# Attention block with depthwise convolution: the rotation of the next query moved one to two score tiles earlier on three engines

## Chip, core and metric

One Trainium2 chip, one core. The metric is the device time of one execution in microseconds (us), as the median of several runs.

## What is computed

The reference, cut to what matters (8 images of 32x32 positions, so L = 1024; 768 channels; 12 heads of 64):

```python
x = _gn(x)                                   # group norm, 32 groups
q = x @ wq.T + bq
k = (x @ wk.T + bk) * scaling
v = x @ wv.T + bv
lepe = conv_5x5_depthwise(v, lepe_w) + lepe_b
theta_shift(x, sin, cos) = x * cos + rotate_every_two(x) * sin
qr, kr = theta_shift(qh, sin, cos), theta_shift(kh, sin, cos)
qk = einsum('bnld,bnmd->bnlm', qr, kr) + mask
out = einsum('bnlm,bnmd->bnld', softmax(qk), vr)
result = x_in + (out + lepe) @ wo.T + bo
```

`rotate_every_two` swaps the two lanes of each pair and negates one of them.

## The kernel before

The channels lie on partitions. A **unit** is one image b and one pair of heads j (128 channels), 8 x 6 = 48 units, numbered t. The six units of an image are followed by its output projection (`after`). The function `step` of each engine writes out one unit; the first unit of an image, the four middle ones (a loop) and the last one (`last=True`) are written out apart. Below, the five units of an image that are not its last are called its **front units**; there are 40 of them.

Within a unit each engine runs through **tiles** i = 0 to 15 of the scores, one tile being 128 queries of one head against all 1024 keys (and a few places more, i = 16 to 20, for what trails behind). For tile i:

- TensorE: `scores(i)` (L739) into `ps`, then `transposes(i - 2)` of the probabilities (L747) into `pt`, then a part of the product with the values (`values`, L757, and L765 for the reciprocals), then a share of the projections of the next unit (`project`, L704). The table SHARE says how many matmuls each tile takes.
- VectorE: adds the mask and takes the minimum of the negated scores (L914, here "the minimum"), which `prob` needs.
- ScalarE: copies the transposed probabilities of tile i - 2 out of PSUM (`turned_out`, L610, into `p_turned`), then the exponential of tile i (L643, into `prob`).

`transposes(i)` waits for the exponential of tile i (s_exp) and for the copy of tile i - 1 (s_ev). Each engine runs its instructions strictly in the order in which they are written. There is one `pt` buffer, and two buffers of `ps`, `prob` and the mask.

Between the tiles stands the side work, in places given by numbers:

- The 25 taps of the convolution. VectorE does 11 itself (`taps`, L877 and L880), with both inputs in SBUF. ScalarE multiplies the other 14 (`tap_products`, L624, two buffers of `tap`), and GpSimd adds them up, k = 1 to 14 (L544). Product n needs the add n - 2 done.
- The rotation of the next unit's k (n = 0) and q (n = 1). ScalarE copies the projection out of PSUM (L576), SyncE swaps lanes with two DMAs into `kq_swap` (`swap`, L432), GpSimd multiplies by the sine (`rotate_sin`, L516), VectorE by the cosine (`rotate_cos`, L836) and adds both (`rotate_sum`, L841), ScalarE rounds to fp16 (`rotated_high`, L582), VectorE takes the rest (`rotated_low`, L845). After the last scores of the unit SyncE copies the halves into the operands of the next unit (`stack_k`, `stack_q`).

Before the change q's steps stand at these places of a front unit: `swap` at i = 10 of SyncE; `rotate_sin` ahead of add k = 10; `rotate_cos`, `rotate_sum`, `rotated_low` at i = 12, 13, 15 of VectorE; `rotated_high` at i = 14 of ScalarE.

Of the kernel before, what the change touches and what calls it, by code (L numbers as in the profile page):

```python
# [319 lines left out]
def main(nc, g, xt, mask, gavg_in, out, w_scr):  # L320
# [3 lines left out]
    with ExitStack() as ctx:  # L324
# [186 lines left out]
        @block.gpsimd  # L511
        def _(pool):
            def rotate_sin(p, n):

                pool.wait_ge(s_swap[n], p * 32 + 32)
                nc.gpsimd.tensor_tensor(kq_swap[:, n, :], kq_swap[:, n, :], sin_sb[:], ALU.mult).then_inc(s_rsin, 1)  # L516

            pool.wait_ge(s_ready, 4)
            for n in range(2):
                rotate_sin(0, n)  # L520

            def step(t, b, j, jn, first, last):

                if not first:
                    pool.wait_ge(s_othi, t + FREE)
                    nc.gpsimd.tensor_tensor(o_split[:, j - 1, 1, :], dw_all[:], o_split[:, j - 1, 0, :],  # L526
                                            ALU.subtract).then_inc(s_otlo, 1)
                for k in range(1, POOL_TAPS + 1):
                    if last and k == 2:
                        for c in range(NT):  # L530
                            g.apply(pool, b + 1, c)
                    for n in range(2):
                        if k == (10 if last else 5 + 5 * n) and not (last and n == 1):
                            rotate_sin(t + 1, n)
                    n = k if k < DW_AT else k - 1
                    if k == DW_AT:
                        pool.wait_ge(s_dw, t * DVE_TAPS + DVE_TAPS)
                    else:
                        pool.wait_ge(s_mul, t * POOL_TAPS + (n + 1))
                    if k == 1:  # L540
                        pool.wait_ge(s_otlo, t + FREE)
                    else:
                        pool.wait_ge(s_add, t * POOL_TAPS + (k - 1) + FREE)
                    nc.gpsimd.tensor_tensor(dw_all[:], tap[:, 0] if k == 1 else dw_all[:],  # L544
                                            dw[:] if k == DW_AT else tap[:, n % 2], ALU.add).then_inc(s_add, 1)
                if last:
                    rotate_sin(t + 1, 1)

            def after(b):

                for a in range(2 * NT):
                    pool.wait_ge(s_res, b * 2 * NT + (a + 1) + FREE)
                    pool.sem_inc(s_gate[1], 1)
                    pool.dma_start(out[b, :, a // 2, a % 2 * HALF:(a % 2 + 1) * HALF],
                                   out_sb[:, a % 2, :]).then_inc(s_store[a % 2], 16)
                    if a > 0:
                        pool.wait_ge(s_store[(a - 1) % 2], b * 16 * NT + 16 * ((a - 1) // 2 + 1))
                        pool.sem_inc(s_stored, 1)
                pool.wait_ge(s_store[1], b * 16 * NT + 16 * NT)
                pool.sem_inc(s_stored, 1)  # L560

            steps(pool, step, after)

        @block.scalar
        def _(act):
            act.wait_ge(s_ready, 4)

            def own_biases(p, jn):
                nc.scalar.activation(biases[:], pbias[:, jn, :], ACT.Copy).then_inc(s_bias, 1)
                act.wait_ge(s_bias, p + 1)  # L570
# [34 lines left out]
            def step(t, b, j, jn, first, last):  # L605
                def turned_out(i):
                    act.wait_ge(s_t, t * NQ + (i + 1) + FREE)
                    if i % NG == 0:
                        act.wait_ge(s_pv, t * NG + max(i // NG - 1, 0) + FREE)
                    nc.scalar.activation(p_turned[:, i // NG % 2, i % 2, :, i // 2 % 2 * P:(i // 2 % 2 + 1) * P],  # L610
                                         pt[:].rearrange("p a (k q) -> p (a k) q", q=P), ACT.Copy).then_inc(s_ev, 1)

                def inverse_out(g):
                    act.wait_ge(s_pv, t * NG + (g + 1) + FREE)
                    nc.scalar.activation(inv_sb[:], pv[:, 1, :], ACT.Copy).then_inc(s_inv, 1)

                def tap_products(k):
                    r, c = k // KS, k % KS
                    if k == 0:
                        act.wait_ge(s_cols, t + 1)  # L620
                        act.wait_ge(s_vpad, t + 1)

                    act.wait_ge(s_add, t * POOL_TAPS + (max(k - 2, 1) if k > 1 else 0) + FREE)
                    nc.scalar.activation(tap[:, k % 2].rearrange("p (r c) -> p r c", c=SIDE),  # L624
                                         v_pad[:, r:r + SIDE, c:c + SIDE], ACT.Identity, scale=dw_cols[:, k:k + 1],
                                         bias=dw_cols[:, COL_LB:COL_LB + 1] if k == 0 else 0.0).then_inc(s_mul, 1)

                def output_high(p, k):

                    act.wait_ge(s_ota, p + 1 + FREE)  # L630
                    nc.scalar.activation(o_split[:, k, 0, :], dw_all[:], ACT.Copy).then_inc(s_othi, 1)  # L631

                ends = GROUP_END_LAST if last else GROUP_END
                own_biases(t + 1, jn)
                for i in range(NQ + 5):
                    if i in INVERSE_AT:
                        inverse_out(INVERSE_AT[i])
                    if LAG <= i < NQ + LAG:
                        turned_out(i - LAG)
                    if i < NQ:  # L640
                        act.wait_ge(s_min, t * NQ + (i + 1) + FREE)
                        act.wait_ge(s_t, t * NQ + max(i - NPROB + 1, 0) + FREE)
                        nc.scalar.activation(prob[:, i % NPROB, :], ps[:, i % 2].rearrange("p a n -> p (a n)"), ACT.Exp, scale=-1.0,  # L643
                                             bias=neg_max[:, i:i + 1], accum_out=rowsum[:, i:i + 1]).then_inc(s_exp, 1)
                    for a in ends:
                        if i == ends[a]:
                            copy_out(t + 1, a)
                    for n in range(1 if last else 2):
                        if i == (18 if last else 9 + 5 * n):
                            rotated_high(t + 1, n)  # L650
                    if i == 2 and not first:
                        output_high(t - 1, j - 1)
                    if i < 2:
                        tap_products(i)
                    elif last:
                        for k in {4: (2,), 8: (3,), 9: (4,), 10: (5,), 11: (6,), 12: (7,), 13: (8, 9), 14: (10,),
                                  15: (11,), 16: (12,), 17: (13,)}.get(i, ()):
                            tap_products(k)
                    elif 4 <= i < POOL_TAPS:
                        tap_products(i - 2)  # L660
                    elif i in (16, 17):
                        tap_products(POOL_TAPS - 18 + i)
                    if last and i == 2:
                        g.root(act, b + 1)
                    if last:
                        for c in {4: (0,), 5: (1, 2), 6: (3, 4), 7: (5,)}.get(i, ()):
                            g.high(act, b + 1, c)
                if last:
                    copy_out(t + 1, 4)
                    output_high(t, j)  # L670
                    copy_out(t + 1, 5)
                value_out(t + 1)
                if last:
                    rotated_high(t + 1, 1)
                act.wait_ge(s_dw, t * DVE_TAPS + DVE_TAPS)
                act.wait_ge(s_pev, t * 6 + 12)
                act.wait_ge(s_mul, t * POOL_TAPS + POOL_TAPS)
                pad(t)
# [143 lines left out]
        def _(dve):  # L822
# [36 lines left out]
            def step(t, b, j, jn, first, last):  # L859
# [46 lines left out]
                for i in range(NQ + 5):  # L906
# [23 lines left out]
                            g.low(dve, b + 1, c)  # L930
                        taps({2: 1, 3: 1, 4: 1, 9: 2, 10: 1, 11: 1, 12: 1, 13: 1, 14: 1, 15: 1}.get(i, 0))
                    else:
                        taps({2: 1, 3: 1, 4: 1, 5: 1, 6: 1, 9: 1, 11: 1, 14: 1, 16: 2, 17: 1}.get(i, 0))
                        if i == 17:
                            dve.wait_ge(s_xs[0], b * 16 * (NT - 1) + j * 16 + 16)
                            if first:
# [3 lines left out]
                                dve.wait_ge(s_xs[1], b * 16 + 16)  # L940
                                g.stats(dve, NT - 1, out_sb[:].rearrange("p a n -> p (a n)"))
                    for n in range(1 if last else 2):
                        if i == (16 if last else 7 + 5 * n):
                            rotate_cos(t + 1, n)
                        if i == (17 if last else 8 + 5 * n):
                            rotate_sum(t + 1, n)
                        if i == (19 if last else 10 + 5 * n):
                            rotated_low(t + 1, n)
                if last:
                    output_sum(t, j)  # L950
# [54 lines left out]
```

## Time and profile before

| what | value |
|---|---|
| median of 3 runs | 4145.11 us (4145.0 to 4145.99) |
| the profiled execution, its own time | 4142.06 us |
| its span in the trace | 4140.4 us |
| mean granted TensorE clock | 0.987 |
| TensorE busy | 94% of the span |
| VectorE busy | 76% |
| ScalarE busy | 72% |
| GpSimd busy | 54% |

Busy shares are means over 40 front units, 8 last units and 8 output projections. Where TensorE is this busy, the time is read best from the places where it is not: each idle stretch of TensorE and what ended it. In the timeline a row gives the start, the length, the engine, the line, the operation with its output and inputs, the count, and in brackets the idle time of that engine just before it with what ended it. An instruction's shown end overlaps the start of the next by about 0.1 us.

### The profile page before, as it was taken

To read this page: it belongs to the slowest core of one execution; us is meant where nothing else is said; L and a number is where in the kernel's file an instruction comes from. 1 tells how busy PE (TensorE), PEld (TensorE's weight loads), DVE (VectorE), ACT (ScalarE), POOL (GpSimd) and SP (SyncE) were. 2 spreads that over 40 slices of the span, in tenths; PEclk is the share of its full clock that TensorE was granted. 3 is DMA by queue.
4 is the path that set the end of the run, shared out by engine and by line. 5 is a ranking of instruction groups with operands and counts; after the bars stand their busy time and mean duration, and the time that the engine had idled before them with its cause. 6 is when DMAs were issued, how large, how long until landed. Compare 5 with 4: busy or idle time off the path is not lost.

```text
span 4140.4 us, 75237 instructions
## 1 busy us (share of the span) xinstructions
PE 3871.4 (94%) x24632; PEld 2257.3 (55%) x24632; DVE 3160.7 (76%) x3300; ACT 2962.0 (72%) x3947; POOL 2245.6 (54%) x972
## 2 busy tenths in 40 slices
PE   3999999999999999999899998999999999999998
PEld 1555545555455554555545555555545555555554
DVE  4788848888488884988758886688866888578883
ACT  3787848788487874888757876578756878478783
POOL 2565635655365663656535665456554666456553
PEclk9999999999999999999999999999999999999999
DMA  7555545555455545555455554555635555355553
GB/s 271 193 172 182 185 139 188 169 177 190 145 174 177 179 162 169 178 174 172 167 170 172 183 174 154 176 183 171 197 131 176 184 174 203 122 193 172 181 186 110
DMA packets 223008, 721.89 MB, mean 174 GB/s; under 512 B 31168, under 2 KB 31424, under 8 KB 218560
## 3 DMA queue, kind: packets, MB, share of 16 engines
q1 hardware_dynamic: 213952, 684.41, 50.5%
q0 software_dynamic: 8832, 34.61, 2.1%
q8 instruction: 127, 2.08, 0.2%
q14 instruction: 97, 0.79, 0.1%
HBM read 555.84 MB, written 34.60 MB: 143 GB/s over the span
## 4 chain that ended last, share of the span: by engine, by line
PE 65%; issue 10%; DMA 6%; ACT 6%; DVE 6%; POOL 4%; DVEq 0%; SPq 0%; ACTq 0%; POOLq 0%
PE pj L704 22%; PE ps L739 11%; PE pv L757 11%; PE pt L747 10%; PE ps L813 9%; DMA mask_sb<-mask_in 6%; POOL dw_all L544 4%; DVE kq L836 3%; ACT p_turned L610 2%; DVE ps L914 2%; PE pv L765 1%; PE ps L716 1%; ACT kq_hi L582 1%; ACT prob L643 1%; DVE neg_max L914 1%
## 5 line engine op out<-in xcount | busy, mean ns | idle before, releaser
L544 POOL TENSOR_TENSOR dw_all<-dw_all,tap 128x1024 f32<-128x1024 f32 x576 | 1443.7, 2506 | 890.2 <-ACT tap L624 879.9
L704 PE MATMUL pj<-xraw,w_sb 128*128 128x512 f16 x5292 | 1278.2, 382 | 56.8 <-DMA w_sb<-w_scr 40.3
L914 DVE CUSTOM_DVE_ANT_0 ps<-ps,mask_sb 128x1024 f32<-128x1024 f32 x768 | 940.3, 1224 | 367.7 <-PE ps L739 314.9
L880 DVE SCALAR_TENSOR_TENSOR dw<-v_pad,dw_cols,dw 128x1024 f32<-128x1024 f32 x480 | 1080.0, 2250 | 1.7
L610 ACT ACTIVATE p_turned<-pt 128x1024 f32<-128x1024 f32 x768 | 785.9, 1023 | 305.9 <-PE pt L747 304.2
L643 ACT ACTIVATE prob<-ps,neg_max 128x1024 f32<-128x1024 f32 x768 | 855.3, 1114 | 200.5 <-DVE neg_max L914 199.6
L747 PE MATMUL pt<-ident,prob 128*128 128x128 f32 x6144 | 810.0, 276 | 92.5 <-ACT p_turned L610 92.5
L747 PEld LDWEIGHTS pt<-ident,prob 128*128 128x128 f32 x6144 | 725.7, 143 | 258.7 <-issue 124.9
L704 PEld LDWEIGHTS pj<-xraw,w_sb 128*128 128x128 f16 x5292 | 489.1, 98 | 645.4 <-issue 155.7
L757 PE MATMUL pv<-p_turned,v_nat 128*64 128x256 f32 x6144 | 780.3, 391 | 28.6 <-ACT p_turned L610 28.6
L624 ACT ACTIVATE tap<-v_pad,dw_cols 128x1024 f32<-128x1024 f32 x672 | 788.2, 1174 | 22.1 <-POOL dw_all L544 21.1
L757 PEld LDWEIGHTS pv<-p_turned,v_nat 128*64 128x64 f32 x6144 | 406.8, 138 | 279.0 <-issue 113.5
L739 PE MATMUL ps<-k_hihi,q_stack 128*128 128x512 f16 x1536 | 462.6, 383 | 46.6 <-ACT prob L643 21.4
L739 PE MATMUL ps<-k_lolo,q_stack 128*128 128x512 f16 x1536 | 462.2, 383 | 0.0
L813 PE MATMUL ps<-o_split,wo_sb 128*128 128x512 f16 x1728 | 374.3, 379 | 0.0
L516 POOL TENSOR_TENSOR kq_swap<-kq_swap,sin_sb 128x1024 f32<-128x1024 f32 x98 | 324.5, 3311 | 45.8 <-DMA kq_swap<-kq 45.8
L526 POOL TENSOR_TENSOR o_split<-dw_all,o_split 128x1024 f32 (+1 forms) x40 | 85.2, 2129 | 400.2 <-ACT o_split L631 400.2
L841 DVE TENSOR_TENSOR kq<-kq,kq_swap 128x1024 f32<-128x1024 f32 x98 | 272.1, 2776 | 35.9 <-POOL kq_swap L516 35.6
L813 PEld LDWEIGHTS ps<-o_split,wo_sb 128*128 128x128 f16 x1728 | 169.1, 98 | 202.1
L964 DVE TENSOR_TENSOR out_sb<-out_sb,x_res 128x512 f32<-128x512 f32 x96 | 66.5, 692 | 273.6 <-ACT out_sb L685 273.6
L739 PEld LDWEIGHTS ps<-k_hihi,q_stack 128*128 128x128 f16 x1536 | 144.4, 99 | 226.0 <-issue 48.8
L685 ACT ACTIVATE out_sb<-ps,cols 128x512 f32<-128x512 f32 x96 | 65.8, 685 | 271.6 <-PE ps L813 271.6
(70 smaller groups left out, 2767.7 us busy)
## 6 DMA issues: line engine op xcount, KB each, us to landing
mask_sb<-mask_in SPq DMA_DIRECT2D x768, 512.0 KB, 3.3
kq_swap<-kq SPq DMA_DIRECT2D x196, 256.0 KB, 2.4
w_sb<-w_scr SPq DMA_DIRECT2D x50, 768.0 KB, 4.4
xraw<-xt_in SPq DMA_DIRECT2D x18, 1536.0 KB, 8.8
k_hihi<-kq_hi SPq DMA_DIRECT2D x196, 128.0 KB, 2.3
k_lolo<-kq_lo SPq DMA_DIRECT2D x196, 128.0 KB, 2.4
x_res<-xt_in SPq DMA_DIRECT2D x96, 256.0 KB, 2.9
out_t<-out_sb POOLq DMA_DIRECT2D x96, 256.0 KB, 3.0
```

What stands on the lines that cost most here:

```text
L516: nc.gpsimd.tensor_tensor(kq_swap[:, n, :], kq_swap[:, n, :], sin_sb[:], ALU.mult).then_inc(s_rsin, 1)
L544: nc.gpsimd.tensor_tensor(dw_all[:], tap[:, 0] if k == 1 else dw_all[:], dw[:] if k == DW_AT else tap[:, n % 2], ALU.add).then_inc(s_add, 1)
L610: nc.scalar.activation(p_turned[:, i // NG % 2, i % 2, :, i // 2 % 2 * P:(i // 2 % 2 + 1) * P], pt[:].rearrange("p a (k q) -> p (a k) q", ...
L624: nc.scalar.activation(tap[:, k % 2].rearrange("p (r c) -> p r c", c=SIDE), v_pad[:, r:r + SIDE, c:c + SIDE], ACT.Identity, scale=dw_cols[ ...
L643: nc.scalar.activation(prob[:, i % NPROB, :], ps[:, i % 2].rearrange("p a n -> p (a n)"), ACT.Exp, scale=-1.0, bias=neg_max[:, i:i + 1], a ...
L704: mm = nc.tensor.matmul(pj[:], w_sb[:, n, k, s, :], xn[:, k, m, h * HALF:(h + 1) * HALF], start=(y == 0), stop=(y == PER - 1))
L739: mm = nc.tensor.matmul(ps[:, i % 2, n, :], q_stack[:, h, q * P:(q + 1) * P], k_part[:, h, n * HALF:(n + 1) * HALF], start=(s == 0), stop= ...
L747: mm = nc.tensor.transpose(pt[:, k // 4, k % 4 * P:(k % 4 + 1) * P], prob[:, i % NPROB, k * P:(k + 1) * P], ident[:])
L757: nc.tensor.matmul(pv[h * HD:(h + 1) * HD, 0, :], v_nat[:, k, h, :], p_turned[:, g % 2, h, k, :], start=(k == 0), stop=(k == NK - 1))
L813: mm = nc.tensor.matmul(ps[:, m % 2, h, :], wo_sb[:, k, s, m * P:(m + 1) * P], o_split[:, k, r, h * HALF:(h + 1) * HALF], start=(k == 0 an ...
L880: ins = nc.vector.scalar_tensor_tensor(image, src, dw_cols[:, w:w + 1], image, ALU.mult, ALU.add)
L914: nc.vector.tensor_tensor_reduce(out=ps[:, i % 2].rearrange("p a n -> p (a n)"), in0=ps[:, i % 2].rearrange("p a n -> p (a n)"), in1=mask_ ...
```

## The change

The rotation of q in the front units moves up. On GpSimd its sine product goes ahead of add k = 8 instead of k = 10. On VectorE `rotate_cos`, `rotate_sum` and `rotated_low` go from i = 12, 13, 15 to 11, 12, 14, and the taps of i = 11 and 14 go to 13 and 15. On ScalarE `rotated_high` goes from i = 14 to 13. The rotation of k (n = 0), the last units, SyncE and TensorE stay as they are. No instruction is added or removed.

```diff
@@ GpSimd, step
-                        if k == (10 if last else 5 + 5 * n) and not (last and n == 1):
+                        if k == (10 if last else 5 + 3 * n) and not (last and n == 1):
                             rotate_sin(t + 1, n)
@@ ScalarE, step
-                        if i == (18 if last else 9 + 5 * n):
+                        if i == (18 if last else 9 + 4 * n):
                             rotated_high(t + 1, n)
@@ VectorE, step
-                        taps({2: 1, 3: 1, 4: 1, 5: 1, 6: 1, 9: 1, 11: 1, 14: 1, 16: 2, 17: 1}.get(i, 0))
+                        taps({2: 1, 3: 1, 4: 1, 5: 1, 6: 1, 9: 1, 13: 1, 15: 1, 16: 2, 17: 1}.get(i, 0))
...
-                        if i == (16 if last else 7 + 5 * n):
+                        if i == (16 if last else 7 + 4 * n):
                             rotate_cos(t + 1, n)
-                        if i == (17 if last else 8 + 5 * n):
+                        if i == (17 if last else 8 + 4 * n):
                             rotate_sum(t + 1, n)
-                        if i == (19 if last else 10 + 5 * n):
+                        if i == (19 if last else 10 + 4 * n):
                             rotated_low(t + 1, n)
```

VectorE before, in a front unit, from what follows the minimum of tile 13 to what follows that of tile 14 (L891 is the scaling of an attention result, L841 the sum of the rotation, L914 the minimum of tile 14, L880 a tap):

```order
L890 REGISTER_ALU
L891 TENSOR_TENSOR o_split<-pv,inv_sb 128x256
L839 REGISTER_ALU
L841 TENSOR_TENSOR kq<-kq,kq_swap 128x1024
L910 REGISTER_ALU
L912 REGISTER_ALU
L914 ISA ps,neg_max<-ps,mask_sb 128x1024
L914 ISA neg_max 128x1
L879 REGISTER_ALU
L880 SCALAR_TENSOR_TENSOR dw<-v_pad,dw_cols,dw 128x1024
```

VectorE after the change, at the same place:

```order
L890 REGISTER_ALU
L891 TENSOR_TENSOR o_split<-pv,inv_sb 128x256
L879 REGISTER_ALU
L880 SCALAR_TENSOR_TENSOR dw<-v_pad,dw_cols,dw 128x1024
L910 REGISTER_ALU
L912 REGISTER_ALU
L914 ISA ps,neg_max<-ps,mask_sb 128x1024
L914 ISA neg_max 128x1
L845 TENSOR_TENSOR kq_lo<-kq,kq_hi 128x1024
```

The sum that stood ahead of the minimum of tile 14 has given its place to a tap, and the tap behind it to `rotated_low` (L845).

ScalarE, in a front unit, from the exponential of tile 13 to that of tile 14 and behind it, before (L624 is the product of tap 11, L610 the copy of tile 12, L582 the rounding of q):

```order
L643 ACTIVATE prob,rowsum<-ps,neg_max 128x1024
L623 REGISTER_ALU
L624 ACTIVATE tap<-v_pad,dw_cols 128x1024
L610 ACTIVATE p_turned<-pt 128x8x128
L641 REGISTER_ALU
L643 ACTIVATE prob,rowsum<-ps,neg_max 128x1024
L581 REGISTER_ALU
L582 ACTIVATE kq_hi<-kq 128x1024
```

and after:

```order
L643 ACTIVATE prob,rowsum<-ps,neg_max 128x1024
L581 REGISTER_ALU
L582 ACTIVATE kq_hi<-kq 128x1024
L623 REGISTER_ALU
L624 ACTIVATE tap<-v_pad,dw_cols 128x1024
L610 ACTIVATE p_turned<-pt 128x8x128
L641 REGISTER_ALU
L643 ACTIVATE prob,rowsum<-ps,neg_max 128x1024
```

The rounding stands now ahead of the tap product and of the copy of tile 12, where it stood behind the exponential of tile 14.

GpSimd, as a difference, in a front unit from add 7 on (L544 the adds, L516 the sine product of q):

```order
 L544 TENSOR_TENSOR dw_all<-dw_all,tap 128x1024
+L516 TENSOR_TENSOR kq_swap<-kq_swap,sin_sb 128x1024
 L539 REGISTER_ALU
 L544 TENSOR_TENSOR dw_all<-dw_all,tap 128x1024
 L539 REGISTER_ALU
 L544 TENSOR_TENSOR dw_all<-dw_all,tap 128x1024
-L516 TENSOR_TENSOR kq_swap<-kq_swap,sin_sb 128x1024
```

The sine product has moved past two adds.

## Rows read from the trace of the kernel before

**Rows 1.** The page, its head and the busy time of TensorE.

```profile
span 4140.4 us, 75237 instructions
...
PE 3871.4 (94%) x24632; PEld 2257.3 (55%) x24632; DVE 3160.7 (76%) x3300; ACT 2962.0 (72%) x3947; POOL 2245.6 (54%) x972
```

**Rows 2.** Waits, the longest of TensorE: us in total, times, longest.

```profile
PE pt L747 <- ACT p_turned L610: 92.5, 57, 2.0
```

**Rows 3.** Busy time by stretch, one middle unit: length, busy by engine, granted clock, DMA.

```profile
1187.93:1260.24 72.31, 70.29 (x470) 42.09 (x468) 62.83 (x63) 58.05 (x79) 43.91 (x18) 1.00 0.54 177
```

**Rows 4.** Timeline of TensorE, its long wait in the first and last front unit.

```profile
169.90 1.06 PE L747 MATMUL pt<-ident,prob 128*128 128x128 f32 x8 [1.69 <-ACT p_turned L610]
...
3979.07 1.07 PE L747 MATMUL pt<-ident,prob 128*128 128x128 f32 x8 [1.69 <-ACT p_turned L610]
```

**Rows 5.** Timeline of TensorE, the same unit as rows 3, tiles 15 and 16.

```profile
1244.57 1.04 PE L747 MATMUL pt<-ident,prob 128*128 128x128 f32 x8
1245.54 1.52 PE L757 MATMUL pv<-p_turned,v_nat 128*64 128x256 f32 x12
1248.75 1.06 PE L747 MATMUL pt<-ident,prob 128*128 128x128 f32 x8 [1.69 <-ACT p_turned L610]
...
1252.07 1.04 PE L747 MATMUL pt<-ident,prob 128*128 128x128 f32 x8
```

**Rows 6.** Timeline of ScalarE, the same unit, tiles 13 to 15.

```profile
1241.33 1.19 ACT L624 ACTIVATE tap<-v_pad,dw_cols 128x1024 f32<-128x1024 f32 x1
1242.41 1.03 ACT L610 ACTIVATE p_turned<-pt 128x1024 f32<-128x1024 f32 x1
1245.54 1.11 ACT L643 ACTIVATE prob<-ps,neg_max 128x1024 f32<-128x1024 f32 x1 [2.10 <-DVE neg_max L914]
...
1246.64 1.05 ACT L582 ACTIVATE kq_hi<-kq 128x1024 f16<-128x1024 f32 x1
1247.59 1.01 ACT L610 ACTIVATE p_turned<-pt 128x1024 f32<-128x1024 f32 x1
```

**Rows 7.** Timeline of VectorE, the same unit, tiles 10 to 15.

```profile
1227.58 3.22 DVE L845 TENSOR_TENSOR kq_lo<-kq,kq_hi 128x1024 f16<-128x1024 f32 x1
...
1231.87 2.24 DVE L880 SCALAR_TENSOR_TENSOR dw<-v_pad,dw_cols,dw 128x1024 f32<-128x1024 f32 x1
...
1235.69 2.99 DVE L836 TENSOR_TENSOR kq<-kq,cos_sb 128x1024 f32<-128x1024 f32 x1
...
1241.00 3.31 DVE L841 TENSOR_TENSOR kq<-kq,kq_swap 128x1024 f32<-128x1024 f32 x1 [0.77 <-POOL kq_swap L516]
1244.23 1.22 DVE L914 CUSTOM_DVE_ANT_0 ps<-ps,mask_sb 128x1024 f32<-128x1024 f32 x1
...
1248.67 1.22 DVE L845 TENSOR_TENSOR kq_lo<-kq,kq_hi 128x1024 f16<-128x1024 f32 x1
```

**Rows 8.** Timeline of GpSimd, the same unit: adds 7 and 8, sine, adds 10 and 11.

```profile
1227.36 2.36 POOL L544 TENSOR_TENSOR dw_all<-dw_all,tap 128x1024 f32<-128x1024 f32 x1 [1.93 <-ACT tap L624]
1230.44 2.59 POOL L544 TENSOR_TENSOR dw_all<-dw_all,tap 128x1024 f32<-128x1024 f32 x1 [0.72 <-ACT tap L624]
...
1237.55 3.35 POOL L516 TENSOR_TENSOR kq_swap<-kq_swap,sin_sb 128x1024 f32<-128x1024 f32 x1
1240.85 5.67 POOL L544 TENSOR_TENSOR dw_all<-dw_all,tap 128x1024 f32<-128x1024 f32 x2
```

**Rows 9.** Tile kq_swap, whole run: sine product (ns min/median/max) and landing of its DMAs.

```profile
L516 POOL TENSOR_TENSOR kq_swap<-kq_swap,sin_sb x98: 2340/3346/3414, 84.9 to 4073.6; 128x1024 f32<-128x1024 f32 x98
...
DMA to landing us min/median/max: 2.2/2.4/5.7
```

**Rows 10.** Timeline of SyncE's queue, the same unit: q's two swap DMAs.

```profile
1221.94 1.11 SPq L432 DMA_DIRECT2D kq_swap<-kq  x2
```

**Rows 11.** Busy time by stretch: a last unit, output projection and next first unit, twice.

```profile
1979.66:2195.28 215.62, 199.11 (x1190) 111.71 (x1190) 135.79 (x159) 134.01 (x179) 102.10 (x52) 0.97 0.49 163
...
3490.55:3701.29 210.74, 195.06 (x1190) 109.41 (x1190) 138.83 (x159) 133.70 (x179) 103.08 (x52) 0.99 0.50 167
```

## The prediction

> **What bounds the kernel.** I read the page first: TensorE is busy for 94% of the span of 4140.4 us [rows 1]. So the time can fall only where TensorE stands idle, or where its work gets less, and the change leaves its work alone. The list of waits says for whom it stands idle longest: for ScalarE's copy of the transposed probabilities, 92.5 us in 57 waits [rows 2]. The busy time by stretch shows how a middle unit divides: 72.31 us, of which TensorE is busy 70.29, at the full granted clock (1.00, the 2.4 GHz level); VectorE has 62.83 and is no bound by its sum [rows 3]. Of the 2.02 us missing, the timeline puts 1.69 in one place, ahead of a group of transposes, and it stands there, 1.69 or 1.70 long, in each of the 40 front units, the first and last of them in [rows 4]. 40 x 1.69 = 67.6 us is therefore the most that this place can give; last units have other waits, which the change does not touch.
>
> **Why TensorE waits there.** Followed backward in one unit (all times below are of this unit, I leave out the leading 12 of 12xx). TensorE is done with the values at 47.06 (45.54 + 1.52) and starts the transposes of tile 14 only at 48.75 [rows 5]. They need the copy of tile 13, which ScalarE begins at 47.59 and ends at 48.60, 0.15 before [rows 6]. That copy came late because the exponential of tile 14 did, after 2.10 idle, at 45.54, and the rounding of q stood behind it (46.64 to 47.59). The exponential waited for the minimum of tile 14, started at 44.23, 1.31 earlier [rows 7]. That minimum stood behind the sum of q's rotation, which began at 41.00 after waiting 0.77 for GpSimd's sine product, and took 3.31. The same kind of two-input VectorE instruction takes 1.22 at 48.67 [rows 7]. The other 2.1 us are GpSimd's: its add had started at 40.85, 0.15 before the sum [rows 8], and sum minus 1.22 is 43.1, the end of that add.
>
> **How the two engines share.** Three pairs of rows fit one description. `rotated_low` at 27.58 started behind the add of 27.36 and took 3.22: its last 1.22 began at 29.6, as the add ended (29.72) [rows 7, 8]. The add of 30.44 started before that instruction ended (30.80), and took 2.59 instead of 2.36, with its 2.36 from 30.7 on. The sine product, 2.34 at its shortest, took 3.35 at 37.55 because the cosine product held on until 38.68 [rows 7 to 9]. So whoever starts first finishes, and the other then runs at full pace.
>
> The Trainium skill has this as a rule (SBUF — State Buffer, "Who interferes with whom"): a VectorE instruction with two SBUF inputs and a GpSimd instruction that reads SBUF contend for a shared port pair, the first to issue holds it, the other blocks fully. By that rule the trace agrees with the full 2.1 us above, and the rule speaks against part of this change, as it would put `rotated_low`, ahead of the last minimum, behind an add. By it the saving is 1.55 us per unit; without it (every instruction at its lone length) it would be 1.69.
>
> **The change, step by step.** Nothing is added, so only places count. An "alone" length is 1.22 for VectorE's instructions, 2.36 for GpSimd's.
>
> - *GpSimd's sine product, now behind add 7.* Its data: the swap is issued at 21.94 and 23.05 at the latest [rows 10]; it lands after 2.4, at worst 5.7 [rows 9], so by 28.8. Add 7 ends at 29.72, so it starts at 29.7, blocked until `rotated_low` of k ends (30.7), and ends at 33.0. That is when add 8 ended before (30.44 + 2.59).
> - *VectorE's cosine product, in the place of the tap at 31.87.* It is blocked until 33.0 and ends at 34.1, as that tap did (2.24). No cost; TensorE's scores come later than this anyway.
> - *Add 8* starts at 33.0, blocked by the cosine product to 34.0, and ends at 36.35. ScalarE's product 10 needs it only at about 37.2, which is 0.8 of spare time.
> - *The sum, now at 35.69* (the place of the cosine product): no wait for the sine, blocked to 36.25, ends at 37.5, where the product there ended at 38.68. Add 9 follows until 39.7, add 10 until 42.0.
> - *The tap in the sum's old place.* VectorE is free at 40.23 (41.00 less its 0.77 idle). The tap is blocked by add 10 until 41.9 and ends at 43.1. The minimum of tile 14 starts at 43.0, not 44.23: 1.2 earlier.
> - *ScalarE's rounding, now at 41.33.* The sum is long done. It takes 0.95 (46.64 to 47.59), so product 11 starts at 42.28 and the copy of tile 12 at 43.36 instead of 42.41. It ends at 44.39, plus 0.15 is 44.54; the transposes of tile 13 stand at 44.57 [rows 5, 6]. This is spare by 0.03, the tightest point of the change.
> - *The exponential of tile 14* can start at 43.0 + 1.31 = 44.3, right behind that copy. The rounding no longer stands behind it. So the copy of tile 13 begins as soon as the transposes are out, 44.57 + 1.04 + 0.03 = 45.65, and ends at 46.66. TensorE may go on at 46.81 and arrives at 47.06. **The wait of 1.69 is gone.**
> - *What is late next.* `rotated_low` of q starts behind the minimum of tile 14, at 44.14. Product 11 ends at 42.28 + 1.19, so add 11 starts at 43.55 and holds on until 45.8. `rotated_low` ends at 47.0, and the minimum of tile 15 starts at 46.95. Then 1.31 to its exponential (48.26), 1.10 for that (45.54 to 46.64), 1.01 + 0.15 for the copy of tile 14: the transposes of tile 15 can start at 50.52. TensorE would be there at 47.06 + 3.32 = 50.38 (3.32 is 48.75 to 52.07 [rows 5]). So 0.14 comes back as a wait, and the saving is 52.07 - 50.52 = **1.55 us per front unit**.
>
> The tail of the unit keeps its order on TensorE; the tap moved to tile 15 falls where GpSimd has nothing to add (its add 11 is over by 46, its next waits for product 12), and SyncE's stacking of k is bound by the last scores as before. So the sum is 40 x 1.55 = 62 us. Against the profiled execution: 4142.06 - 62 = 4080. The median of the runs is 3.05 above that execution, so I forecast **4083 us**. Edits with one answer: the k rotation and the last units are unchanged.
>
> Bounds. The tap at 40.23 has both ends in rows: alone it would take 1.22, fully blocked 3.31; 2.9 is worked out above, near the upper. If `rotated_low` ran alone, the 0.14 vanishes (1.69 in all); at 3.3 it ends at 47.4, and the saving is 1.1. The latter end gives 4145 - 44 = 4101, the former 4077.5. Below them lies what batch ends do: a last unit, the output projection and the next first unit take between 210.74 and 215.62 us together, the shortest and longest of seven in this one execution, at granted clocks of 0.99 and 0.97 [rows 11]; as the units before them shorten, they may fall out differently. A shift of all eight by 1 us either way is 8 us.
>
> **The rivals.**
>
> - *All of it.* The locks fall so that `rotated_low` is not held. 1.69 x 40: 4077.5 us. For it: the spare time of 0.25 ahead of tile 14. Against: add 11 starts 0.6 before it.
> - *The wait moves.* The rounding pushes the copy of tile 12 back by 0.95, with 0.03 to spare. If it is later by up to 0.95 more, the transposes of tile 13 wait instead; about 0.45 of that is absorbed before tile 15, the rest is lost. Saving 1.55 - 0.5 = 1.05 per unit: 4103 us. For it: the thin margin. Against: the exponential of tile 13 is already bound by ScalarE's own order.
> - *Slower.* The sine product now stands two adds earlier and waits for the swap's landing with all adds behind it, and ScalarE's product 10 waits for add 8, with the exponential of tile 13 behind it. The spare time is 29.7 - 28.8 at the worst landing, plus 0.8. From a landing at 30.5 on each us is lost, and from 32.1 (9 us behind the issue) the kernel is slower. At 12 us it would be 2.4 x 40 = 96 us more, 4241 us. Against it: no landing over 5.7 in 196 [rows 9].
> - *Nothing.* Something that no row shows puts TensorE's wait elsewhere at its full length: 4145 us.
>
> **Chances.** Forecast 0.62, all of it 0.13, the wait moves 0.17, nothing (or under 8 us) 0.04, slower 0.04. The range of 8 in 10 goes from 4072 (all of it, with batch ends short) to 4102 (the moved wait). 0.2% is 8.3 us, about what a measurement of this kernel can tell from no change; the first three cases lie beyond it: faster 0.92, same 0.04, slower 0.04.
>
> **What would show it.** In a middle unit of the changed trace: a length of about 70.8 us; no idle ahead of the transposes of tile 14, 0.1 to 0.2 ahead of those of tile 15; the sum at about 1.8 us without a wait for GpSimd; the minimum of tile 14 some 4.3 us behind that of tile 13; `rotated_low` of q at 2.9 instead of 1.22. An idle stretch over 0.3 ahead of the transposes of tile 13 would say the wait moved. The forecast is wrong if the unit stays over 72 us, or if GpSimd waits for `kq_swap` in front units.

## The result and the profile after

The changed kernel takes 4105.8 us (median of 6, 4103.47 to 4110.5), against 4144.39 us for the kernel before in the same series (median of 6). The ratio is 0.991, with a 95% interval of 0.9897 to 0.9922: faster by 0.9%. The forecast was 4083 us, with a range of 4072 to 4102. The direction was right, the size was not, and the range missed the result by 4 us.

The profiled execution takes 4106.67 us (before: 4142.06), with a span of 4105.0 us. The list of waits of the changed kernel (us in total, times, longest), the lines that matter, beside [rows 2]:

```profile
DVE ps L914 <- DMA mask_sb<-mask_in: 40.2, 42, 2.0
...
PE pj L161 <- DVE st L147: 34.3, 9, 19.6
...
PE pt L747 <- ACT p_turned L610: 20.8, 16, 2.0
...
PE pj L704 <- ACT kq L576: 16.5, 46, 0.8
```

TensorE's wait for the copies of the transposes fell from 92.5 us in 57 waits to 20.8 in 16: more than the 67.6 us of the front units. And yet the span fell by 35.4 us only. Three lines have grown: VectorE waits for the mask 40.2 us (2.6 before, in 3 waits), TensorE's projection for ScalarE's `kq` copy 16.5 us in 46 waits (9.4 in 12 before), and TensorE for VectorE's statistics 34.3 us (28.0 before).

A middle unit by stretch, from one `v_nat` copy of VectorE to the next (length, busy by engine, clock, DMA):

```profile
1246.35:1317.47 71.12, 70.61 (x470) 41.93 (x468) 62.82 (x63) 57.88 (x80) 45.70 (x18) 1.00 0.55 179
```

It is 71.12 us long, where it was 72.31 [rows 3]: 1.20 less, not 1.55. Of the 40 front units 32 are middle units (the other 8 are the first of their image). All 32 lie between 71.10 and 71.14 us, and between 72.31 and 72.33 in the kernel before.

**The place that was forecast.** TensorE, tiles 15 and 16 and the end of one unit of the changed kernel, then the start of the next unit:

```profile
1232.85 1.04 PE L747 MATMUL pt<-ident,prob 128*128 128x128 f32 x8
1233.81 1.51 PE L757 MATMUL pv<-p_turned,v_nat 128*64 128x256 f32 x12
1235.26 1.09 PE L747 MATMUL pt<-ident,prob 128*128 128x128 f32 x8
...
1237.73 1.04 PE L704 MATMUL pj<-xraw,w_sb 128*128 128x512 f16 x4
1238.76 1.06 PE L747 MATMUL pt<-ident,prob 128*128 128x128 f32 x8
...
1241.01 3.67 PE L757 MATMUL pv<-p_turned,v_nat 128*64 128x256 f32 x32 [0.33 <-ACT p_turned L610]
...
1252.45 1.04 PE L747 MATMUL pt<-ident,prob 128*128 128x128 f32 x8
1253.68 1.68 PE L704 MATMUL pj<-xraw,w_sb 128*128 128x512 f16 x7 [0.19 <-ACT kq L576]
```

The 1.69 ahead of the transposes of tile 14 (1235.26) is gone. From those of tile 13 to those of tile 15 TensorE takes 5.91 (38.76 - 32.85), where it took 7.50 (52.07 - 44.57 [rows 5]): 1.59 less. The small wait left ahead of tile 15 has no bracket, because a matmul's shown end is later than its successor can start. A group of four projection matmuls is shown as 1.04 long, but a group that waits for nothing starts 0.88 after its start. So the wait can be read from the starts: four projection matmuls, then transposes, are 1.03 apart here (37.73 to 38.76), and were 0.88 (51.19 to 52.07 in the trace of before). That is 0.15, the forecast said 0.14.

VectorE in the same unit, with the start of the next:

```profile
1228.41 3.11 DVE L880 SCALAR_TENSOR_TENSOR dw<-v_pad,dw_cols,dw 128x1024 f32<-128x1024 f32 x1
1231.44 1.22 DVE L914 CUSTOM_DVE_ANT_0 ps<-ps,mask_sb 128x1024 f32<-128x1024 f32 x1
1232.58 0.14 DVE L914 DVE_READ_ACCUMULATOR2_ANT neg_max<- 128x1 f32 x1
1232.58 2.67 DVE L845 TENSOR_TENSOR kq_lo<-kq,kq_hi 128x1024 f16<-128x1024 f32 x1
1235.18 1.22 DVE L914 CUSTOM_DVE_ANT_0 ps<-ps,mask_sb 128x1024 f32<-128x1024 f32 x1
...
1240.55 3.00 DVE L880 SCALAR_TENSOR_TENSOR dw<-v_pad,dw_cols,dw 128x1024 f32<-128x1024 f32 x1
...
1246.35 0.69 DVE L850 COPY v_nat<-ps 128x512 f32<-128x512 f32 x1 [0.24 <-PE ps L716]
1246.96 1.35 DVE L905 COPY dw_cols<-cols 128x30 f32 x1
1248.23 1.22 DVE L914 CUSTOM_DVE_ANT_0 ps<-ps,mask_sb 128x1024 f32<-128x1024 f32 x1
```

Laid over the trace of before at the transposes of tile 13 (11.72 later there), the tap ahead of the minimum of tile 14 takes 3.11 (forecast 2.9), that minimum starts at 43.16 (43.0), `rotated_low` takes 2.67 (2.9) and the minimum of tile 15 starts at 46.90 (46.95).

**The place that was not.** The last rows show it. The copy of the unit's 30 convolution columns, `dw_cols` (L905), takes 1.35 us for 30 elements a partition. In the kernel before, at the same place of the unit:

```profile
1259.64 0.69 DVE L850 COPY v_nat<-ps 128x512 f32<-128x512 f32 x1 [0.24 <-PE ps L716]
1260.24 0.55 DVE L905 COPY dw_cols<-cols 128x30 f32 x1
1260.72 1.22 DVE L914 CUSTOM_DVE_ANT_0 ps<-ps,mask_sb 128x1024 f32<-128x1024 f32 x1
```

GpSimd in the same unit of the changed kernel, its last adds:

```profile
1239.75 6.01 POOL L544 TENSOR_TENSOR dw_all<-dw_all,tap 128x1024 f32<-128x1024 f32 x2 [5.58 <-ACT tap L624]
1245.91 2.36 POOL L544 TENSOR_TENSOR dw_all<-dw_all,dw 128x1024 f32<-128x1024 f32 x1
```

Its last add runs until 1248.27, and the copy ends at 1248.31. Before, that add ran from 1258.39 to 1260.76, and the copy ended at 1260.79. So the copy ends with the add both times; the add now comes 0.8 us later against the unit's end (1.05 ahead of the copy instead of 1.85). Behind the copy stand the minimum of tile 0 and ScalarE's exponential. ScalarE, at the unit's start:

```profile
1249.62 1.11 ACT L643 ACTIVATE prob<-ps,neg_max 128x1024 f32<-128x1024 f32 x1 [2.15 <-DVE neg_max L914]
...
1252.94 0.68 ACT L576 ACTIVATE kq<-pj,biases 128x512 f32<-128x512 f32 x1
```

It waits 2.15 us, its `kq` copy ends at 1253.62, and TensorE's next projection group starts at 1253.68. At the same place in the kernel before nothing is awaited:

```profile
1265.74 1.04 PE L747 MATMUL pt<-ident,prob 128*128 128x128 f32 x8
1266.61 2.11 PE L704 MATMUL pj<-xraw,w_sb 128*128 128x512 f16 x9
```

There the projection starts 0.87 behind the transposes, here 1.23: 0.36 is lost. The unit then adds up. From the copy of its values to the transposes of tile 13 it is 0.37 longer (57.62 against 57.25), from there to those of tile 15 it is 1.59 shorter, and to the next unit's copy 0.02 longer: 1.20, as measured.

This loss is not in all 40 front units. In the first unit of each image an output projection (or the head of the kernel) has gone before, and the `dw_cols` copy takes 0.17 to 0.18 us in both kernels. In the other 32 and in the 8 last units it takes 1.32 to 1.37 us, 0.54 to 0.57 before.

**The last units.** Stretches of last units up to the copy of their values, two of eight, before:

```profile
1476.61:1565.89 89.28, 80.74 (x506) 49.12 (x504) 67.47 (x81) 66.50 (x88) 55.87 (x24) 0.94 0.46 161
...
2483.95:2575.25 91.30, 80.58 (x506) 48.60 (x504) 66.06 (x81) 66.50 (x88) 56.29 (x24) 0.94 0.46 157
```

and after:

```profile
1459.72:1551.42 91.70, 82.38 (x506) 50.08 (x504) 68.24 (x80) 66.55 (x88) 56.69 (x24) 0.93 0.45 158
...
2951.59:3045.17 93.58, 84.07 (x506) 51.06 (x504) 65.92 (x81) 66.41 (x88) 57.51 (x24) 0.91 0.45 155
```

All eight together take 725.97 us before and 739.77 after, 13.8 more. In a last unit TensorE waits for VectorE's statistics right behind the minimum of tile 0, before and after:

```profile
975.09 2.17 PE L161 MATMUL pj<-st,kq 128*128 128x2 f32 x18 [1.04 <-DVE st L147]
```

```profile
965.07 2.14 PE L161 MATMUL pj<-st,kq 128*128 128x2 f32 x14 [1.84 <-DVE st L147]
```

The wait is 0.8 longer by the same copy, 6.4 us in eight units. The rest goes with the granted clock, 0.91 to 0.94 in these stretches instead of 0.94 to 0.98; TensorE is busy for 659.68 us in the eight, with the same 506 matmuls each for which it took 640.21 before. In the unit of the two rows above, the granted clock is 0.50 (the 1.2 GHz level) from 966.2 to 979.8, soon behind the wait; in the kernel before it is 0.50 from 977.2 to 980.6 and from 994.4 to 1001.0.

The sum: the 32 middle units take 2275.91 us instead of 2314.30 (38.4 less), the eight first units with what stands ahead of them (the head of the kernel once, an output projection seven times) 928.60 instead of 939.07 (10.5 less), the eight last units 13.8 more. That is 35.1 of the 35.4 us by which the span fell.

### The profile page after: what moved, and what is told of

Same layout as the page of the kernel before. It is cut to its first block, busy times and chain, and to the rows that moved or that the text cites. A ratio compares the mean times of both kernels' runs of the same rounds, so it can differ in the third digit from the quotient of the medians.

```text
span 4105.0 us, 75237 instructions
## 1 busy us (share of the span) xinstructions
PE 3901.3 (95%) x24632; PEld 2266.3 (55%) x24632; DVE 3161.7 (77%) x3300; ACT 2958.1 (72%) x3947; POOL 2320.9 (57%) x972
## 4 chain that ended last, share of the span: by engine, by line
PE 65%; issue 13%; ACT 7%; POOL 5%; DVE 5%; SPq 2%; DMA 2%; DVEq 1%; ACTq 0%; POOLq 0%
PE pj L704 20%; PE pv L757 11%; PE ps L739 11%; PE pt L747 10%; PE ps L813 9%; POOL dw_all L544 4%; DVE ps L914 2%; ACT prob L643 2%; DMA mask_sb<-mask_in 2%; ACT p_turned L610 2%; ACT tap L624 1%; SPq L438 1%; PE pv L765 1%; PE pj L161 1%; DVE dw L880 1%
## 5 line engine op out<-in xcount | busy, mean ns | idle before, releaser
L544 POOL TENSOR_TENSOR dw_all<-dw_all,tap 128x1024 f32<-128x1024 f32 x576 | 1519.5, 2638 | 774.6 <-ACT tap L624 752.7
L914 DVE CUSTOM_DVE_ANT_0 ps<-ps,mask_sb 128x1024 f32<-128x1024 f32 x768 | 941.2, 1226 | 395.2 <-PE ps L739 290.0
L880 DVE SCALAR_TENSOR_TENSOR dw<-v_pad,dw_cols,dw 128x1024 f32<-128x1024 f32 x480 | 1082.2, 2254 | 3.1
L610 ACT ACTIVATE p_turned<-pt 128x1024 f32<-128x1024 f32 x768 | 787.1, 1025 | 272.9 <-PE pt L747 272.2
L747 PE MATMUL pt<-ident,prob 128*128 128x128 f32 x6144 | 813.9, 276 | 20.8 <-ACT p_turned L610 20.8
L624 ACT ACTIVATE tap<-v_pad,dw_cols 128x1024 f32<-128x1024 f32 x672 | 788.2, 1174 | 22.2 <-POOL dw_all L544 21.2
L516 POOL TENSOR_TENSOR kq_swap<-kq_swap,sin_sb 128x1024 f32<-128x1024 f32 x98 | 323.6, 3302 | 45.4 <-DMA kq_swap<-kq 45.4
L845 DVE TENSOR_TENSOR kq_lo<-kq,kq_hi 128x1024 f16<-128x1024 f32 x98 | 259.5, 2648 | 13.4 <-ACT kq_hi L582 13.4
L554 POOL DMA_DIRECT2D out_t<-out_sb x96 | 52.5, 547 | 379.1 <-DVE out_sb L964 357.5
```

The source lines that it names most:

```text
L747: mm = nc.tensor.transpose(pt[:, k // 4, k % 4 * P:(k % 4 + 1) * P], prob[:, i % NPROB, k * P:(k + 1) * P], ident[:])
L880: ins = nc.vector.scalar_tensor_tensor(image, src, dw_cols[:, w:w + 1], image, ALU.mult, ALU.add)
L914: nc.vector.tensor_tensor_reduce(out=ps[:, i % 2].rearrange("p a n -> p (a n)"), in0=ps[:, i % 2].rearrange("p a n -> p (a n)"), in1=mask_ ...
```

## The experiments

Single executions of one kernel were up to 21 us apart on the chips used here. So the length of a middle unit in the profile, which repeats within 0.06 us in each trace, carries most verdicts, and the time the rest. Every kernel was timed beside the kernel before, whose median was 4143 to 4146 us each time. The expectations of the first four were written from the trace of the changed kernel. Unit lengths came out within 0.2 us of them, whole times up to 9 us off.

**1. The copy out of the way.** It goes behind the minimum of tile 0, and in last units also behind the aggregation of the statistics.

```diff
-                nc.vector.tensor_copy(dw_cols[:], cols[:, j, :]).then_inc(s_cols, 1)
                 for i in range(NQ + 5):
...
+                        if i == 0:
+                            nc.vector.tensor_copy(dw_cols[:], cols[:, j, :]).then_inc(s_cols, 1)
```

> The changed kernel, with VectorE's copy of the unit's convolution weights (dw_cols) moved from ahead of the minimum of tile 0 to behind it. Theory A (the copy waits for GpSimd's last add of the unit, 1.35 us instead of 0.55, and holds up the minimum of tile 0, the first projection copy and TensorE's projection): front unit 70.76 us instead of 71.12, the wait for ScalarE's kq copy near 6.7 us gone, TensorE's wait for st in the last units about 0.7 instead of 1.83; about 4082 us in all. Rival B (TensorE lost the time to half-clock stretches at the ends of the images, which fell out differently): front unit 71.12, time within 8 us of 4106. Rival C (the new wait of VectorE for the mask DMA is the cause): the wait for mask_sb stays, unit 71.1.

4073.16 us (4 runs), ratio 0.9825 (0.9798 to 0.9852). VectorE at a unit's start:

```profile
1239.62 1.23 DVE L913 CUSTOM_DVE_ANT_0 ps<-ps,mask_sb 128x1024 f32<-128x1024 f32 x1 [0.27 <-PE ps L739]
1240.77 0.14 DVE L913 DVE_READ_ACCUMULATOR2_ANT neg_max<- 128x1 f32 x1
1240.77 0.17 DVE L934 COPY dw_cols<-cols 128x30 f32 x1
```

and the unit:

```profile
1167.89:1238.65 70.76, 70.43 (x470) 41.98 (x468) 61.66 (x62) 58.02 (x80) 45.67 (x18) 1.00 0.55 181
```

The copy takes 0.17, the minimum waits only for its scores, the unit is 70.76 as theory A said, the wait for `kq` falls to 9.9 us in 14 waits (9.4 in 12 in the kernel before), and that of VectorE for the mask falls from 40.2 us in 42 waits to 11.7 in 11. 70.76 is 1.55 under 72.31: without the copy's wait the forecast's own term appears in full. Last units take 719.75 us together; the whole time came out 9 us under what theory A said. Theories B and C fall as explanations of the front units.

**2. The same move in the kernel before.** The same edit, made in the kernel before.

> The kernel before, with the same move of the dw_cols copy alone. Theory A: no wait of TensorE hangs on it in front units before, so they stay at 72.32 us, and the last units give about 0.4 us each: 4141 us. If the copy cost TensorE something in the kernel before too, front units fall below 72.2 and the time below 4136.

4145.8 us, ratio 0.9999 (0.9986 to 1.0011). The middle unit is 72.35 us. The copy takes 0.18 instead of 0.55, and nothing comes of it: at 0.55 it was covered. So the change turned a harmless wait into one that counts. The 4 us expected from the last units did not come: their wait for the statistics is 0.1 us shorter each, not 0.4, and the eight take 727.64 us, against 725.97 of the kernel before.

**3. `rotated_low` back behind the minimum of tile 15.**

```diff
-                        if i == (19 if last else 10 + 4 * n):
+                        if i == (19 if last else 10 + 5 * n):
                             rotated_low(t + 1, n)
```

> The changed kernel, with rotated_low of q back at i = 15 and all else as changed. If rotated_low ahead of the minimum of tile 15 makes ScalarE's copy of tile 14 and product 12 late, and through GpSimd's adds 12 to 14 also the dw_cols copy: the hidden 0.15 us ahead of the transposes of tile 15 and the 0.36 us at the unit's start both go, front unit about 70.6, about 4080 us. Rival (only the wait ahead of tile 15 hangs on it): unit 70.97, copy still 1.35 us, 4100 us.

4076.76 us (4069.26 to 4084.41), ratio 0.9826 (0.9795 to 0.9857). The unit, then VectorE at its end:

```profile
1243.48:1314.07 70.59, 70.26 (x470) 42.02 (x468) 60.65 (x63) 58.13 (x80) 45.23 (x18) 1.00 0.55 180
```

```profile
1314.68 0.60 DVE L905 COPY dw_cols<-cols 128x30 f32 x1
1315.19 1.22 DVE L914 CUSTOM_DVE_ANT_0 ps<-ps,mask_sb 128x1024 f32<-128x1024 f32 x1
```

Both waits go with one number: the unit is 70.59, and the copy is back at 0.60. This names the origin of the late add. The steps between are read from the rows: `rotated_low` at i = 14 is held by GpSimd's add 11, so the exponential of tile 15 is late, the copy of tile 14, tap product 12, and with it add 12. Add 12 starts 0.99 behind the transposes of tile 15 in the changed kernel, 0.03 behind them in the kernel before, and 0.05 ahead of them here. VectorE's last tap (3.00 us at 1240.55 above) is then held by add 12 and holds add 13. Of the moves tried one by one, this is the only one that did harm.

**4. GpSimd's part alone.** The kernel before, with one number of the diff:

```diff
-                        if k == (10 if last else 5 + 5 * n) and not (last and n == 1):
+                        if k == (10 if last else 5 + 3 * n) and not (last and n == 1):
```

> The kernel before, with one part of the change alone: GpSimd's sine product of q ahead of add 8; VectorE and ScalarE as before. Theory A: the sum of the rotation starts at once, waits only for add 10, the minimum of tile 14 comes 1.2 us earlier, the wait ahead of the transposes of tile 14 falls from 1.69 to about 0.5, dw_cols copy stays at 0.55; front unit 71.1 us, last units as before: 4097 us. Rival (the moves on VectorE and ScalarE are what removes the wait): unit 72.2 to 72.4, 4144 us.

4105.8 us, ratio 0.9908 (0.9879 to 0.9936): the same as the whole change. The unit is 71.27 us, the copy 0.56. TensorE ahead of the transposes of tile 14:

```profile
1311.11 1.06 PE L747 MATMUL pt<-ident,prob 128*128 128x128 f32 x8 [0.64 <-ACT p_turned L610]
```

The wait falls from 1.69 to 0.64 (0.5 expected; the unit came out 0.17 over). So the sine product's place is worth 1.05 us, and VectorE's and ScalarE's moves take the rest of this wait (a middle unit is 0.15 shorter with them, 71.12), and the whole time shows nothing of it. In this trace the last units take 724.59 us together, 15 less than with the whole change.

**5. ScalarE's rounding back at i = 14.**

```diff
-                        if i == (18 if last else 9 + 4 * n):
+                        if i == (18 if last else 9 + 5 * n):
                             rotated_high(t + 1, n)
```

> The changed kernel, with ScalarE's rounding of q back at i = 14, all else as changed. Theory (by the rows of the changed kernel): the exponential of tile 14 starts as now, the rounding stands behind it again, so the copy of tile 13 and the transposes of tile 14 come 0.7 us later, rotated_low at i = 14 waits for the rounding, the minimum of tile 15 and the transposes of tile 15 come 0.9 us later: front unit 72.0 us, about 4140 us. Rival (the rounding's place costs nothing, the gain is GpSimd's and VectorE's): front unit 71.1, 4106 us.

4145.67 us, ratio 1.0003 (0.999 to 1.0016); the unit is 72.04 us, as expected. With the other moves made, the rounding's place is worth 0.92 us per unit, about all that the change gained in time (40 x 0.92 = 37). This is not the rounding's worth alone: `rotated_low`, now at i = 14, waits for it 2.22 us in a unit (102.0 us in 50 waits in all, 13.4 in 10 in the changed kernel), and that wait is part of the 0.92. TensorE waits in two places again, 0.64 and 0.21:

```profile
1316.00 1.07 PE L747 MATMUL pt<-ident,prob 128*128 128x128 f32 x8 [0.64 <-ACT p_turned L610]
```

**6. Both mends.** The edits of experiments 1 and 3 together.

> Both mends of the changed kernel: dw_cols copy behind the minimum of tile 0 and rotated_low of q at i = 15. Theory A: in front units they remove one and the same wait at the unit's start, so they do not add up: front unit 70.59 as with rotated_low alone, TensorE's wait for st in last units under 1.0; 4066 to 4074 us. Rival (they act apart): front unit 70.2, 4055 us.

4068.06 us (4058.46 to 4079.1), ratio 0.9808 (0.9776 to 0.984). The unit is 70.59 us, as with experiment 3 alone. They remove the same wait and do not add up, as theory A had it. The times alone would not settle it: two of the four runs are near 4059, close to the rival's 4055.

**7. TensorE's shares.** With both mends of experiment 6, two of TensorE's projection matmuls go from tile 16 to tile 17.

```diff
-SHARE = (9, 9, 9, 9, 9, 9, 6, 6, 6, 9, 5, 4, 4, 6, 0, 0, 4, 4, 0)
+SHARE = (9, 9, 9, 9, 9, 9, 6, 6, 6, 9, 5, 4, 4, 6, 0, 0, 2, 6, 0)
```

> As e6_copy_late_low15, and TensorE's projection shares of tiles 16 and 17 are 2 and 6 matmuls instead of 4 and 4. Theory: the 0.33 us that TensorE waits ahead of the last values product (for the copy of tile 15) is filled, since the transposes of tile 15 start 0.43 us earlier and two more matmuls stand behind them: front unit 70.26, 13 us less than e6_copy_late_low15, about 4057 us. Rival (the copy of tile 14 holds the transposes of tile 15): front unit 70.59.

4053.25 us (4049.68 to 4056.06), ratio 0.9778 (0.9757 to 0.98). The unit:

```profile
1234.79:1304.97 70.18, 70.18 (x470) 41.98 (x468) 60.23 (x62) 58.21 (x80) 45.24 (x18) 1.00 0.55 181
```

70.18 us with TensorE busy for 70.18, and no idle row left in it: 0.41 less than with the mends alone, where 0.33 was expected. This version beats both kernels, by 90 us the one before and by about 52 the changed one.

**8. The copy moved in the last units alone.** The edit of experiment 1, with the copy left at its place in front units.

> The changed kernel, dw_cols copy behind the minimum of tile 0 in the last units alone. Theory A: front units stay at 71.12, copy there 1.35; TensorE's wait for st in last units falls from 1.83 to about 0.9, and a last unit with the output projection takes about 1.0 to 2.5 us less than the 92.5 it takes on average in the changed kernel: 4086 to 4098 us. Rival (the longer ends come from the granted clock alone, by where its half-speed stretches fall, whatever this wait does): st wait 0.9, but ends still 92.5 us, 4106 us.

(The 92.5 us in it is the last unit up to the copy of its values, without the output projection.) 4094.05 us (4089.25 to 4100.74), ratio 0.9878 (0.9854 to 0.9902). Middle units stay at 71.11, the wait for the statistics is 0.94, and the eight last units take 728.26 us together instead of 739.77: 11.5 us back, of which 8 x 0.9 = 7.2 is the wait itself. The other 4 lie within what single traces scatter (below). The rival, that the ends stay at 92.5 whatever this wait does, is out: they take 91.0 on average, and all four runs are below the lowest of the changed kernel (4103.47).

**9. The copy on ScalarE.** At the same time of the unit, on another engine:

```diff
                 own_biases(t + 1, jn)
+                nc.scalar.activation(dw_cols[:], cols[:, j, :], ACT.Copy).then_inc(s_cols, 1)
...
-                nc.vector.tensor_copy(dw_cols[:], cols[:, j, :]).then_inc(s_cols, 1)
```

> The changed kernel, with the dw_cols copy taken from VectorE and put on ScalarE, behind its copy of the biases, so still at the unit's start beside GpSimd's last add. Theory A (it is the sharing between VectorE and GpSimd that stretched the copy): ScalarE's copy takes 0.3 us or less although the add is running, the minimum of tile 0 starts right behind v_nat's copy, front unit 70.76 us, about 4075 us. Rival (something else at the unit's start holds VectorE up, or any engine's access is slowed beside the add): the copy takes over 1 us on ScalarE, or the minimum of tile 0 stays 1.27 us behind v_nat's copy, front unit 71.1, 4106 us.

4078.16 us (4075.96 to 4081.79), ratio 0.9843 (0.9826 to 0.9859); the unit is 70.75 us. GpSimd and ScalarE at the unit's start:

```profile
1241.74 2.36 POOL L544 TENSOR_TENSOR dw_all<-dw_all,dw 128x1024 f32<-128x1024 f32 x1
```

```profile
1243.44 0.23 ACT L635 ACTIVATE dw_cols<-cols 128x30 f32 x1
```

In the middle of the add, the same copy takes ScalarE 0.23 us. So it is not the add as such that slows a copy, but that VectorE and GpSimd shut each other out.

## Why the prediction was wrong

- *What bounds the kernel, and why TensorE waits:* right. All 40 waits of 1.69 are gone, and undoing single parts brings them back in about the sizes that the chain gives (0.64 with the rounding's and VectorE's old places, where 0.5 was expected; 0.64 and 0.21 with the rounding's alone).
- *The steps up to the transposes of tile 15:* right to 0.2 us. The tap took 3.11 instead of 2.9, so the minimum of tile 14 started 0.16 late; `rotated_low` behind it took 2.67 instead of 2.9, and ended on time, because its end hangs on add 11 and not on its own start. The saving there is 1.59 against 1.55.
- *"The tail of the unit keeps its order on TensorE":* this is the step that failed. It followed TensorE alone, and looked at GpSimd only for one tap. The forecast's own chain had the copy of tile 14 end late enough to bind; tap product 12 stands behind that copy, adds 12 to 14 behind the product, and the `dw_cols` copy beside the last add. In the trace of before the copy took 0.55, where it takes 0.17 to 0.18 alone: the sign was there, in a row that was not read. The forecast put the tail and the next unit's start at nothing; it cost 0.36 us in each of the 32 middle units, 11.5 us.
- *"The last units are unchanged":* their order is, their start is not. They begin with the same copy, with TensorE waiting behind it: 0.8 us each directly, and 13.8 us for all eight with the clock, in this pair of traces. The forecast had allowed 8 us for what batch ends do, as chance. Together 25.3 us were left out, of the 26.6 by which the span's 35.4 fell short of 62.
- *The rivals.* "The wait moves" has the right size by accident (4103 us) and the wrong place: the transposes of tile 13 wait for nothing; the rounding's thin margin of 0.03 held. None of the rivals named a wait of VectorE for GpSimd outside tiles 10 to 15. No landing of the swap came late (at most 5.1 us), and GpSimd's wait for `kq_swap` stayed at 45.4 us in 10 waits (45.8 in 10 before). In the slower case the price of a landing after 12 us is mis-added; counted from its own 32.1 it is 2.95 us a unit, 118 us, not 96.
- *The range* had no term for the tail, which is why 4105.8 lies outside.

The Trainium skill names this too (SBUF — State Buffer, "Who interferes with whom"): a copy on VectorE can enter a two-port mode, and then contends with GpSimd like an instruction with two SBUF inputs. The traces agree, with 0.17 us alone and 1.35 beside the add, and 0.23 on ScalarE. The forecast used the page's rule for the long instructions and did not apply it to this short one.

**What stays open.** Why the granted clock in last units fell further in some kernels than in others. With the same wait for statistics (0.94), the eight last units take 719.75 us in experiment 1 and 728.26 in experiment 8; with 1.09 they take 735.02 in experiment 3, more than the 725.97 of the kernel before with 1.04. The two traces with a wait of 1.84 have the longest, 739.77 in the changed kernel and 739.02 in experiment 5. So 6.4 of the 13.8 us are shown to be the copy's, and the other 7.4 are not. The order inside last units is the same, what differs is when they begin. Whether that is their starting state or chance was not told apart, and it moves totals by up to some 17 us (717.99 in experiment 7 against 735.02 in experiment 3).

## What to carry to other kernels

When a wait goes, follow every engine that was late because of it, or is late now, to the end of the loop and into the next turn, not only the one that is the bound. Where two engines shut each other out, look for the short instructions too: compare each one's length with its shortest in the same trace, since a 0.17 us copy that takes 0.55 is a warning that costs nothing yet. And try the parts of such a change one by one: one number did as much here as all of them, and one of the moves worked against the others.

## What the hardware showed

- A copy of 128x30 fp32 within SBUF took VectorE 0.12 to 0.18 us alone, and 0.55, 0.60 and 1.35 when GpSimd's add (2.36 us, both inputs in SBUF) had started earlier (before, experiment 3, after); its end was within 0.05 us of the add's each time. The same copy took ScalarE 0.23 us in the middle of such an add.
- VectorE's minimum (PSUM and SBUF in, PSUM out) kept its 1.20 to 1.23 us in all 768 instances, whatever GpSimd did beside it.
- A wait of 0.15 us of TensorE behind matmuls of 128x512 left no idle row in the timeline; it showed only in the distance of two starts (1.03 instead of 0.88).
- Executions of one and the same kernel spread over 21 us (4137.24 to 4158.19 for the kernel before on one chip), while the middle units of its one trace differ by 0.02 us at a granted clock of 1.00. The clock of a last unit was anything from 0.89 to 0.98 over the kernels here.
